# A transformer layer in float32: x turned by VectorE from 32-feature blocks, and v projected between two feed-forward chunks

**Profile.** One profiled execution on the slowest core, in us unless ns is written; L12 is line 12 of the kernel. 1 busy time (PEld: TensorE's weight loads), 2 busy tenths in 40 slices (PEclk: granted clock), 3 DMA queues, 4 the chain that ended last, 5 costly groups with the idle time before them and its releaser, 6 DMA issues.

```text
span 4435.3 us, 151196 instructions
## 1 busy us (share of the span) xinstructions
PE 4316.3 (97%) x51984; PEld 3791.2 (85%) x51984; DVE 3748.7 (85%) x9739; ACT 3417.8 (77%) x5889; POOL 3613.0 (81%) x4620
## 2 busy tenths in 40 slices
PE   4999999999999999999999999999999999999998
PEld 4888888888888888888888888888888888888886
DVE  4888888888888888888888888888888888888886
ACT  2777777777777777777778777877777777777776
POOL 4788888878888888788888878888887888888887
PEclk7999999999999999999999999999999999999999
DMA  4444444444444444444444444444444444444442
GB/s 110 122 129 129 125 131 126 130 120 131 125 129 128 129 130 124 124 129 129 126 131 125 131 121 131 126 130 129 127 130 119 128 130 128 126 131 127 130 126 60
DMA packets 756258, 555.92 MB, mean 125 GB/s; under 512 B 95872, under 2 KB 755328, under 8 KB 755456
## 3 DMA queue, kind: packets, MB, share of 16 engines
q1 hardware_dynamic: 755456, 545.81, 45.6%
HBM read 69.47 MB, written 67.11 MB: 31 GB/s over the span
## 4 chain that ended last, share of the span: by engine, by line
PE 75%; issue 13%; DVE 6%; ACT 3%; SPq 2%; DMA 1%; DVEq 0%; POOL 0%; ACTq 0%; POOLq 0%
PE oT_ps L697 11%; PE bankB L656 10%; PE bankC L656 10%; PE bankC L635 10%; PE s_ps L670 9%; PE sT_ps L684 8%; PE bankA L710 5%; PE bankA L765 5%; DVE rest_sb L468 5%; PE bankB L635 4%; ACT nT_parts L425 3%; PE bankA L629 2%; SPq L238 1%; DMA stack<-parts 1%; SPq L210 0%
## 5 line engine op out<-in xcount | busy, mean ns | idle before, releaser
L390 ACT ACTIVATE prob_sb<-sT_ps 128x1024 f32<-128x1024 f32 x1024 | 1049.5, 1025 | 770.8 <-PE sT_ps L684 753.6
L498 DVE TENSOR_REDUCE max_sb<-s_ps 128x8 f32<-128x1024 f32 x1024 | 1230.5, 1202 | 24.8 <-PE s_ps L670 14.8
L263 POOL TENSOR_TENSOR parts<-rest_sb,parts 128x512 bf16<-128x512 f32 x512 | 584.1, 1162 | 266.0 <-ACT parts L364 266.0
L670 PE MATMUL s_ps<-stack 96*128 96x128 bf16 x8192 | 638.5, 221 | 31.3 <-issue 15.0
L670 PEld LDWEIGHTS s_ps<-stack 96*128 96x128 bf16 x8192 | 485.3, 98 | 209.8 <-issue 178.7
L684 PE MATMUL sT_ps<-stack 99*128 99x128 bf16 x8192 | 629.1, 219 | 1.3 <-ACT prob_sb L390 1.3
L697 PE MATMUL oT_ps<-prob_sb,v_ones 128*32 128x128 f32 x16384 | 554.0, 276 | 2.2 <-ACT prob_sb L390 2.2
L656 PE MATMUL bankB<-w_sb,h_sb 128*128 128x128 f32 x4096 | 513.1, 278 | 2.4 <-ACT h_sb L371 2.4
L684 PEld LDWEIGHTS sT_ps<-stack 99*128 99x128 bf16 x8192 | 504.3, 98 | 3.0 <-ACT prob_sb L390 1.8
L656 PE MATMUL bankC<-w_sb,h_sb 128*128 128x128 f32 x4096 | 499.2, 275 | 0.0
L635 PE MATMUL bankC<-nT_parts,w_parts 128*128 128x512 f32 x1536 | 467.0, 412 | 27.2 <-DVE rest_sb L468 4.9
(11 more groups left out here) (80 smaller groups left out, 9321.4 us busy)
## 6 DMA issues: line engine op xcount, KB each, us to landing
stack<-parts SPq DMA_DIRECT2D x3072, 128.0 KB, 2.4
x_sb<-in_x SPq DMA_DIRECT2D x256, 256.0 KB, 3.0
out<-out_sb SPq DMA_DIRECT2D x256, 256.0 KB, 2.3
stack<-max_parts SPq DMA_DIRECT2D x768, 8.0 KB, 1.9
w_sb<-in_L_conv_w SPq DMA_DIRECT2D x2, 256.0 KB, 3.1
be_row<-in_L_conv_ln_b SPq DMA_DIRECT2D x2, 256.0 KB, 19.9
g_row<-in_L_conv_ln_g SPq DMA_DIRECT2D x2, 256.0 KB, 22.7
bo_row<-in_L_conv_bo SPq DMA_DIRECT2D x1, 256.0 KB, 8.7
```

Of the source, the lines that this page charges most:

```text
L263: pool.tensor_tensor(parts[:, r % 2, 3 * c + LO], rest_sb[:, c], parts[:, r % 2, 3 * c + MID], ALU.subtract).then_inc(lo_split, 1)
L390: act.activation(prob_sb[:, s % 2], sT_ps[:], ACT.Exp, scale=float(D) ** -0.5).then_inc(exp_done, 1)
L498: dve.reduce_max(max_sb[:, (r - lag) % 2, :, s], s_ps[:].rearrange("p (h k) -> p h k", h=H), AX.X).then_inc(max_done, 1)
L670: ins = pe.matmul(s_ps[:, h * P:(h + 1) * P], stack[0:PROD, (r - lag) % 4, 0, h, tok], stack[0:PROD, (r - lag) % 4, 1, h, tok], start=True ...
```

**Timings so far.**

- time, median of 3 runs: 4438.13 us (4436.37 to 4440.16)
- the profiled execution: 4437.33 us, span 4435.3 us
- PE busy (matmul / weight load): 4316.3 us (97%) / 3791.2 us (85%)
- DVE (VectorE) busy: 3748.7 us (85%)
- ACT (ScalarE) busy: 3417.8 us (77%)
- POOL (GpSimd) busy: 3613.0 us (81%)
- DMA engines, queue of SyncE: 755456 packets, 545.81 MB, 45.6%
- transposes of x, mean of one matmul: 273 ns x 4 per step, pipelined
- granted TensorE clock: 0.99

**Reference program.**

```python
B, R, K, M = (16, 64, 128, 128)
H, D = (8, 16)
FF = 512
q = (route @ wq + bq).reshape(b_, r_, k_, H, D)
k = (route @ wk + bk).reshape(b_, r_, k_, H, D)
v = (route @ wv + bv).reshape(b_, r_, k_, H, D)
scores = jnp.einsum('brkhd,brnhd->brknh', q, k) / D ** 0.5
attn = jax.nn.softmax(scores, axis=3)
out = jnp.einsum('brknh,brnhd->brkhd', attn, v).reshape(b_, r_, k_, m_)
out = out @ wo + bo
x = _layernorm(route + out, ln1_g, ln1_b)
ff = jax.nn.relu(x @ w1 + b1) @ w2 + b2
return _layernorm(x + ff, ln2_g, ln2_b)
```

**Modification.** x is loaded a second time, as four DMAs of 32 features each, which lay 32 x 32 blocks so that VectorE's blockwise transpose yields x transposed, directly in SBUF. ScalarE rounds the HI part from there, after the second layer norm's first half instead of before it. GpSimd makes the REST part, where it had joined the two parts to x. The four transposes on TensorE go, and v is projected after the first feed-forward chunk instead of after the second. Bias and gain rows are held once and broadcast over the four sequences when they are read. In the diff, `x_turned` is the semaphore of VectorE's transpose.

```diff
@@ -60,6 +61,7 @@
     LAST = LEAD + (G - LEAD) // UNROLL * UNROLL
     assert UNROLL % 4 == 0 and LEAD < LAST < G
     x_g = x.rearrange("b r k m -> (b r) k m").rearrange("(g s) k m -> g k s m", s=SEQS)
+    x_b = x.rearrange("b r k (j c) -> (b r k) j c", c=BLK).rearrange("(g t q) j c -> g j q t c", q=BLK, t=SEQS * P // BLK)
     out_g = out.rearrange("b r k m -> (b r) k m").rearrange("(g s) k m -> g k s m", s=SEQS)
 
     with ExitStack() as ctx:
...
@@ -77,15 +79,14 @@
...
-        bo_row, b2_row = sb("bo_row", [P, SEQS, P]), sb("b2_row", [P, SEQS, P])
-        be1_row, g1_row = sb("be1_row", [P, SEQS, P]), sb("g1_row", [P, SEQS, P])
-        g2_row, be2_row = sb("g2_row", [P, SEQS, P]), sb("be2_row", [P, SEQS, P])
+        bo_row, b2_row, be1_row, g1_row, g2_row, be2_row = (sb(n, [P, P]) for n in ("bo_row", "b2_row", "be1_row", "g1_row", "g2_row", "be2_row"))
         x_sb = sb("x_sb", [P, 2, SEQS, P])
+        x_blocks = sb("x_blocks", [P, 2, SEQS * P])
...
@@ -197,7 +203,12 @@
             def by_feature(v):
                 return v.rearrange("(h d a) -> d h a", h=H, a=1)
 
-            sp.dma_start(x_sb[:, 0], x_g[0]).then_inc(x_loaded[0], DMA)
+            def load_blocks(g, r):
+
+                for j in range(P // BLK):
+                    sp.dma_start(x_blocks[j * BLK:(j + 1) * BLK, r % 2].rearrange("q (t c) -> q t c", c=BLK), x_b[g, j]).then_inc(blocks_loaded[r % 2], DMA)
+
+            load_blocks(0, 0)
             for dst, src in ((wq_in[:].rearrange("p h d -> p (h d)"), wq), (wk_in[:].rearrange("p h d -> p (h d)"), wk), (wv_sb[:], wv),
                              (bq_col[:], by_feature(bq)), (bk_col[:], by_feature(bk))):
                 sp.dma_start(dst, src, allow_slow_non_contiguous=True).then_inc(qk_loaded, DMA)
...
@@ -222,10 +235,11 @@
                     sp.dma_start(out_g[t + (r - 7)], out_sb[:, (r - 7) % 2]).then_inc(out_stored[(r - 7) % 2], DMA)
                 if live(t, r, -1):
                     if (v := upto(t, r, 0)) is not None:
-                        sp.wait_ge(xT_done, v)
+                        sp.wait_ge(x_turned, v)
                     if (v := upto(t, r, 0)) is not None:
                         sp.wait_ge(xb_done, v)
                     sp.dma_start(x_sb[:, (r + 1) % 2], x_g[t + (r + 1)]).then_inc(x_loaded[(r + 1) % 2], DMA)
+                    load_blocks(t + (r + 1), r + 1)
                 if live(t, r, 2):
                     sp.wait_ge(max_parts_made, upto(t, r, 2, plus=1))
                     for part in range(MAXROWS):
...
@@ -301,25 +315,25 @@
                     pool.wait_ge(x_loaded[(r - 1) % 2], upto_dma(t, r, 1))
                     if (v := upto(t, r, 5, plus=1)) is not None:
                         pool.wait_ge(z_done, v)
-                    pool.tensor_tensor(xb_sb[:, (r - 1) % 4], x_sb[:, (r - 1) % 2], bo_row[:],
+                    pool.tensor_tensor(xb_sb[:, (r - 1) % 4], x_sb[:, (r - 1) % 2], each_seq(bo_row),
                                        ALU.add).then_inc(xb_done, 1)
                 if live(t, r, 0):
 
-                    pool.wait_ge(xT_lo, upto(t, r, 0, plus=1))
+                    pool.wait_ge(xT_hi, upto(t, r, 0, plus=1))
                     if (v := upto(t, r, 0)) is not None:
-                        pool.wait_ge(v_done, v)
-                    pool.tensor_tensor(xT_sb[:], xT_parts[:, HI].bitcast(F32), xT_parts[:, REST].bitcast(F32),
-                                       ALU.add).then_inc(xT_joined, 1)
+                        pool.wait_ge(k_done, v)
+                    pool.tensor_tensor(xT_parts[:, REST], xT_sb[:], xT_parts[:, HI].bitcast(F32),
+                                       ALU.subtract).then_inc(xT_lo, 1)
                 if live(t, r, 7):
...
@@ -397,15 +411,13 @@
                     relu(t, r, 6, 3)
 
                 exponentials(t, r, 1)
-                if live(t, r, 0):
-                    act.wait_ge(xT_done, upto(t, r, 0, plus=1))
+                if live(t, r, 7):
+                    apply2(t, r, 7, 1)
+                if live(t, r, 0):
+                    act.wait_ge(x_turned, upto(t, r, 0, plus=1))
                     if (v := upto(t, r, 0)) is not None:
                         act.wait_ge(k_done, v)
-                    if (v := upto(t, r, 0)) is not None:
-                        act.wait_ge(xT_joined, v)
-                    act.activation(xT_parts[:, HI], A[:], ACT.Copy).then_inc(xT_hi, 1)
-                if live(t, r, 7):
-                    apply2(t, r, 7, 1)
+                    act.activation(xT_parts[:, HI], xT_sb[:], ACT.Copy).then_inc(xT_hi, 1)
                 if live(t, r, 5):
                     act.wait_ge(shift1_done, upto(t, r, 5, plus=1))
                     if (v := upto(t, r, 5)) is not None:
...
@@ -548,13 +560,12 @@
 
                 row_max(t, r, 1)
                 if live(t, r, 0):
-                    dve.wait_ge(xT_hi, upto(t, r, 0, plus=1))
+                    dve.wait_ge(blocks_loaded[r % 2], upto_dma(t, r, 0, per=P // BLK * DMA))
                     if (v := upto(t, r, 0)) is not None:
-                        dve.wait_ge(k_done, v)
+                        dve.wait_ge(v_done, v)
                     if (v := upto(t, r, 0)) is not None:
-                        dve.wait_ge(xT_joined, v)
-                    dve.tensor_tensor(xT_parts[:, REST], A[:], xT_parts[:, HI].bitcast(F32),
-                                      ALU.subtract).then_inc(xT_lo, 1)
+                        dve.wait_ge(xT_lo, v)
+                    dve.transpose(xT_sb[:], x_blocks[:, r % 2]).then_inc(x_turned, 1)
                 if live(t, r, 6):
                     add_y(t, r, 0)
                     dve.wait_ge(y_done, upto(t, r, 6, per=2, plus=1))
...
@@ -713,13 +723,6 @@
                 if live(t, r, 6):
                     hidden(t, r, 6, 2)
                     hidden(t, r, 6, 3)
-                if live(t, r, 0):
-                    pe.wait_ge(x_loaded[r % 2], upto_dma(t, r, 0))
-                    if (v := upto(t, r, 5, plus=1)) is not None:
-                        pe.wait_ge(z_done, v)
-                    elif (v := upto(t, r, 0)) is not None:
-                        pe.wait_ge(v_copied, v)
-                    transposes(A, [x_sb[:, r % 2, s] for s in range(SEQS)]).then_inc(xT_done, 1)
 
                 scores(t, r, 1)
                 scores_turned(t, r, 1)
...
@@ -738,6 +741,10 @@
                     transposes(B, [n_sb[:, s] for s in range(SEQS)]).then_inc(nT_done, 1)
                 if live(t, r, 0):
                     pe.wait_ge(xT_lo, upto(t, r, 0, plus=1))
+                    if (v := upto(t, r, 5, plus=1)) is not None:
+                        pe.wait_ge(z_done, v)
+                    elif (v := upto(t, r, 0)) is not None:
+                        pe.wait_ge(v_copied, v)
                     three_products(A[:], wq_parts[:], xT_parts).then_inc(q_done, 1)
                     if (v := upto(t, r, 6, per=2, plus=2)) is not None:
                         pe.wait_ge(y_done, v)
...
@@ -757,14 +764,14 @@
                                  ident[:]).then_inc(maxT_done, 1)
                 if live(t, r, 5):
                     hidden(t, r, 5, 0)
-                    hidden(t, r, 5, 1)
-                if live(t, r, 0):
-                    pe.wait_ge(xT_joined, upto(t, r, 0, plus=1))
+                if live(t, r, 0):
                     pe.wait_ge(rest_made, upto(t, r, 0, per=2, plus=1))
                     for s in range(SEQS):
                         ins = pe.matmul(A[:, s * P:(s + 1) * P], xT_sb[:, s * P:(s + 1) * P],
                                         wv_sb[:], start=True, stop=True)
                     ins.then_inc(v_done, 1)
+                if live(t, r, 5):
+                    hidden(t, r, 5, 1)
                 if live(t, r, 3):
                     if live(t, r, 2):
                         pe.wait_ge(max_parts_made, upto(t, r, 2, plus=1))
```

More of the change, by code:

```diff
@@ L43 @@
 VW = 32
+BLK = 32
 EPS = 1e-5
@@ L121, in build @@
         x_loaded = [sem("x_loaded0"), sem("x_loaded1")]
+        blocks_loaded = [sem("blocks_loaded0"), sem("blocks_loaded1")]
         stack_loaded = [sem("stack_loaded0"), sem("stack_loaded1")]
@@ L124, in build @@
         out_stored = [sem("out_stored0"), sem("out_stored1")]
-        xT_done, q_done, k_done, v_done = sem("xT_done"), sem("q_done"), sem("k_done"), sem("v_done")
+        q_done, k_done, v_done = sem("q_done"), sem("k_done"), sem("v_done")
         s_done, maxT_done, sT_done, pv_done = sem("s_done"), sem("maxT_done"), sem("sT_done"), sem("pv_done")
@@ L129, in build @@
         nT_done, f1_done, f2_done = sem("nT_done"), sem("f1_done"), sem("f2_done")
-        xT_hi, hi_split, v_copied, exp_done = sem("xT_hi"), sem("hi_split"), sem("v_copied"), sem("exp_done")
+        x_turned, xT_hi, hi_split, v_copied, exp_done = sem("x_turned"), sem("xT_hi"), sem("hi_split"), sem("v_copied"), sem("exp_done")
         nT_hi, h_ready = sem("nT_hi"), sem("h_ready")
@@ L144, in build, with each_seq @@
```

(22 more changed lines are left out.)

**Estimate beforehand.** TensorE was taken to bound the kernel, busy for 97% of the span. Gains of 0.44 and 0.4 us less 0.05 for DMAs give 0.79 us per step, 202 us over 256 steps, so 4236 us; range 4165 to 4400 us.

**After the run.** New time over old: 0.9735, so faster.

The changed kernel takes 4322.07 us (median of 4 runs, 4320.96 to 4323.71); the kernel before takes 4439.15 us in the same comparison. The ratio is 0.9735, with a 95% interval of 0.9718 to 0.9752. So it is 2.65% faster, 117 us, where 202 us had been forecast.

A forecast was written before the change was run, and what follows sets the result against it.

The forecast's parts named there:

- The transposes: TensorE's four transposes of x per step: removing them was to save 0.44 us of TensorE per step.
- The gap before the second chunk: Second feed-forward chunk's weight load stood 0.53 us until VectorE read k; v product fills it, counted as 0.4 us per step.
- The rest part of x from GpSimd: Made just before q, to end near 2007.1 us, with q at about 2008.2; about a microsecond left, no wait expected.
- VectorE's load: VectorE exchanges a subtraction for a transpose, so its load was to stay; no saving was counted.
- The price of the added DMAs: 2,048 packets of 128 bytes per step in one queue, some ahead of the stack copies: 0.05 us per step taken off.
- The strongest rival, 4580 us: 128-byte packets cost like 1 KB; scores wait for the stack, step 17.4 us, kernel about 4580 us; chance of slower 0.16.

**Why the prediction was right in direction and too large by 85 us.**

**What decided the outcome.** The changed kernel is 117 us faster because TensorE, which sets the pace, has 0.69 us less to do or to wait for in an undisturbed step (16.825 to 16.133 us from one q product to the next); over 256 steps that would be 177 us. Some 70 us of it are lost again, because the scores now wait for the copies that build the stack, 0.27 us in the mean step. Most of that wait, 46 us, comes from the place of the new loads of x, four DMAs of 32-feature blocks, which stand in SyncE's queue ahead of the stack copies. The first stack copy goes out 7.25 instead of 6.50 us after q, and the last one lands at 17.68 instead of 16.96 (medians), while the scores are due at 17.6 in a step that short. With the same loads issued behind the stack copies, for the group after next, the kernel took 4279.2 us; without any of them 4275.6 us.

**Where the 85 us went.** The forecast was a gain of 0.84 us a step less 0.05 us for the DMAs, so 0.79 us; measured were 0.41 us (16.96 to 16.55 in the mean). Of the 0.38 us that are missing, 0.15 us, or 38 us in all, is work and waiting that TensorE did not save in an undisturbed step. For the other 0.23 us, or 59 us: what the mean step loses beyond an undisturbed one grew by 0.28 us, nearly all of it the wait for the stack, where 0.05 us had been taken off for the DMAs. The start of the kernel gave some 11 us back that were in no sum.

**The transposes (0.44 us a step): right for their own time, but not all of it was gained.** A step before the change had them for 0.436 us from their start to the next stage's. What was not seen is that they also covered a latency. TensorE now begins the down product 0.05 us after ScalarE's relu of the last chunk has ended, and the stretch from the scores before it to the end of the first half of the down product (the feed-forward's second matrix) is 0.09 us longer, 2.82 instead of 2.74. That it is the relu which makes all of this 0.09 us is argued from these starts; no run took it apart.

**The gap before the second chunk (0.4 us): right in mechanism and nearly in size for a step without other waits,** 2.83 to 2.47 us from the first feed-forward chunk to the product of the attention weights with v, so 0.36 us. In the whole it is worth less, since a later wait hides behind an earlier one: with v put back behind the second chunk the kernel took 4359.4 us, only 37 us more, where 256 times 0.36 us are 92. The rest part of x from GpSimd was in time, as said: 1.2 us ahead of q. VectorE's load did not stay as it was, as had been forecast, but fell by 46 us.

**The price of the added DMAs (0.05 us a step): this is the term that failed most.** It was sized by where the DMA engines are idle, between the loads of x and the stack copies. In engine time the loads do fit there: their packets took 6,773 us, which over 16 engines and 256 steps is 1.65 us a step, and the four slices of the profile that had been seen empty are 1.8 us long together. But they also take time in the one queue, 2.05 us for the four in one step of the trace, where the pause ahead of the small copies had been 2.44 us long, and what stands behind them is delayed. In the mean the three small copies of the row maxima go out 5.01 instead of 4.57 us after q, the first stack copy comes 2.28 instead of 2.15 us behind them, and the scores of the next step wait for the last of the twelve. And the forecast left out that this chain had little room: the stack landed 1.3 us before the scores in the mean step before the change, 0.5 us or less in one step of ten. A step shorter by 0.69 us uses that up by itself. This is the part that stays without any block DMA, 0.086 us a step or 22 us; the other 46 us are the blocks' own. Whether they are paid in issues or in packets has no single answer: three issues fewer gave 13 us, fifteen sixteenths of the packets fewer gave 14 us.

**The strongest rival, 4580 us, needed a packet of 128 bytes to be as dear as one of 1 KB.** The packets' records in the trace of the changed kernel speak against it: the 524,288 packets of 128 bytes took 12.9 ns of a DMA engine each in the mean, the 393,216 packets of 1 KB 60.0 ns. The rival's direction, scores that wait for the stack, is nevertheless what took some 70 us of the gain away.

**Not in the sum at all:** the start. The six rows of constants are now loaded 64 KB each instead of 256 KB, and TensorE waits 9.3 us instead of 20.1 for what hangs on the constants. That the smaller rows make this difference is read from the traces; no run took them alone. The account then closes: some 16 us up to the eleventh step (10.8 of them from this wait), 245 steps of 0.41 us or 101 us, and 1 us lost at the end, together 116 us, which is the difference of the two spans.

**What to carry to other kernels.**

Before a load is added to a queue, list what stands behind it and when the bottleneck engine needs the last of that; an idle stretch of the DMA engines is no room if the queue behind it feeds the critical engine. A load that doesn't depend on the step can go behind the urgent copies, if it is issued a step earlier than seems needed: here that brought 43 us, while the same place without the earlier step made a kernel of 6317.9 us out of one of 4322.1, as each step then waited some 7.7 us for the loads. And when the bottleneck's work shrinks, subtract the saving from the margin of each transfer that it waits for, at the late tenth of the steps and not at the median.

**What the runs showed of the hardware that was not expected.**

Small packets are cheap each and dear by the byte. By the packets' records in the trace of the changed kernel, one of 128 bytes took 12.9 ns of a DMA engine in the mean, one of 256 bytes 20.3, one of 512 bytes 28.7 and one of 1 KB, from SBUF to SBUF, 60.0. That is 9.9, 12.6, 17.8 and 17.1 GB/s per engine. The Trainium skill, "DMA: Bandwidth & Descriptors", section Specifications, puts the smallest transfer that reaches the line's rate at 512 bytes; the trace agrees in so far as the rate rises up to 512 bytes and not beyond.

When the same loads of x were issued behind the stack copies for the very next group, they came too late and TensorE stood idle for 6.8 us in one step of the trace. The granted clock was 0.71 in the mean of that stretch, 0.67 in the mean of the next 4.4 us of work, both with a part at the lower level and a part at the upper, and 1.00 after that. The lower of the two levels is 1.2 GHz, the upper 2.4 GHz; the whole execution of that kernel had 0.85 instead of 0.99. The Trainium skill, "TensorE: Matmul & The Clock Gate", section "What's actually happening", states that an idle array goes to half the rate and a busy one back to the full rate; the trace agrees. So a wait as long as this one in the bottleneck engine costs more than its length: the busy time of the matmuls rose from 4177.6 to 4686.9 us with the same 50,954 of them.
